# A state-space block on eight cores: chunk 1's Silu moved ahead of the last decays, its projections between the first steps, and a third pair of exponent banks

**Trace summary.** One profiled execution on the slowest core, in us unless ns is written; L12 is line 12 of the kernel. 1 busy time (PEld: TensorE's weight loads), 2 busy tenths in 40 slices (PEclk: granted clock), 3 DMA queues, 4 the chain that ended last, 5 costly groups with the idle time before them and its releaser, 6 DMA issues.

```text
span 199.8 us, 2230 instructions; the slowest of 8 cores (183.3 to 199.8 us)
## 1 busy us (share of the span) xinstructions
PE 182.8 (91%) x674; PEld 75.1 (38%) x674; DVE 142.7 (71%) x251; ACT 115.1 (58%) x164; POOL 129.4 (65%) x136
## 2 busy tenths in 40 slices
PE   7888999998999869995899799978999999998994
PEld 2232344443334313331232232215444634543694
DVE  1698599832999962658467866799992999994600
ACT  2514256837999469661736546778748466440470
POOL 3198937896999689991999900006982799981000
PEclk9996788888888865688568888885588888899999
DMA  4893069940299800000999400000000000000001
GB/s 82 227 225 111 13 74 307 281 182 3 40 223 251 337 2 3 0 0 0 203 295 162 183 0 0 0 3 0 0 0 2 2 2 0 0 0 3 0 0 52
DMA packets 8868, 16.33 MB, mean 82 GB/s; under 512 B 1268, under 2 KB 5112, under 8 KB 8856
## 3 DMA queue, kind: packets, MB, share of 16 engines
q1 hardware_dynamic: 8856, 16.19, 31.3%
HBM read 15.79 MB, written 0.39 MB: 81 GB/s over the span
## 4 chain that ended last, share of the span: by engine, by line
PE 46%; ACT 4%; issue 1%; DVE 0%; ACTq 0%
PE stage_ps L1150 16%; PE da_ps L1111 10%; PE stage_ps L1127 6%; PE ab_ps L1157 2%; PE da_ps L1307 1%; PE stage_ps L1148 1%; ACT da_ps L522 1%; PE stage_ps L1136 1%; ACT xn L510 1%; PE ab_ps L1314 1%; PE stage_ps L1314 1%; PE ab_ps L1031 1%; PE ab_ps L1258 1%; ACT dt_first L528 1%; PE ab_ps L1246 1%
## 5 line engine op out<-in xcount | busy, mean ns | idle before, releaser
L440 POOL TENSOR_TENSOR own_d<-dtu,own_d 128x512 f32<-128x512 f32 x32 | 39.4, 1269 | 2.7 <-DVE part L778 2.7
L428 POOL TENSOR_TENSOR own_d<-dtu,brep 128x512 f32<-128x512 f32 x28 | 34.6, 1272 | 6.7 <-DMA brep<-bc_scratch 5.0
L1111 PE MATMUL da_ps<-diag_a,dt_pair 32*128 32x512 f32 x128 | 30.0, 824 | 5.9 <-ACT h_all L510 3.2
L510 ACT ACTIVATE xn<-da_ps 128x1024 f32<-128x1024 f32 x22 | 21.9, 1021 | 11.8 <-PE da_ps L1111 11.8
L451 POOL TENSOR_TENSOR xn<-xn,brep 128x512 f32<-128x512 f32 x10 | 12.4, 1266 | 23.6 <-DVE xn L820 23.6
L522 ACT ACTIVATE da_ps<-log_odd,cols 128x512 f32<-128x512 f32 x32 | 21.5, 686 | 10.7 <-DVE xn L820 4.4
L502 ACT ACTIVATE da_ps<-dt_first,cols 128x512 f32<-128x512 f32 x32 | 20.9, 681 | 9.4 <-DVE part L778 5.5
L778 DVE CUSTOM_DVE_ANT_0 da_ps<-da_ps,own_d 128x512 f32<-128x512 f32 x30 | 20.2, 708 | 7.7 <-ACT da_ps L502 7.0
L1026 PE MATMUL ab_ps<-h_all,wconv 128*128 128x512 f32 x40 | 21.0, 680 | 0.0
L1111 PEld LDWEIGHTS da_ps<-diag_a,dt_pair 32*128 32x128 f32 x128 | 9.6, 231 | 21.0 <-ACT h_all L510 8.4
L1150 PE MATMUL stage_ps<-xn,ident 128*128 128x512 f32 x24 | 13.0, 675 | 0.0
(11 more groups left out here) (233 smaller groups left out, 319.0 us busy)
## 6 DMA issues: line engine op xcount, KB each, us to landing
brep<-bc_scratch SPq DMA_DIRECT2D x15, 512.0 KB, 11.7
own_d<-bc_scratch SPq DMA_DIRECT2D x8, 512.0 KB, 11.7
front_a<-in_x SPq DMA_DIRECT2D x2, 256.0 KB, 5.5
front_a<-in_convw_t SPq DMA_DIRECT2D x1, 512.0 KB, 6.2
x_late<-in_x SPq DMA_DIRECT2D x2, 256.0 KB, 7.8
w<-in_w_t SPq DMA_DIRECT2D x2, 256.0 KB
brep<-bc_scratch SPq DMA_DIRECT2D x2, 256.0 KB, 6.7
win<-in_win_t SPq DMA_DIRECT2D x1, 256.0 KB, 4.3
```

Source lines behind the costliest of these rows:

```text
L428: pool.tensor_tensor(drive[:, i % RING, :], dtu[0][:, half, :], brep[:, n, :], ALU.mult).then_inc(S["drive_pool"], 1)
L440: pool.tensor_tensor(own_d[:, i, :], dtu[OWN][:, half, :], own_d[:, NSTATE + n, :], ALU.mult).then_inc(S["own_drive"], 1)
L510: act.activation(e_places[q % E_RING], step_banks[step_slot(q)], ACT.Exp).then_inc(S["e_done"], 1)
L1111: last = pe.matmul(step_banks[step_slot(q)][:, k, :], dt_pair[rows, half, first:first + P], diag_a[rows, half * NSTATE:(half + 1) * NSTATE ...
```

**Old kernel.**

- median of 3 runs: 201.41 us (201.03 to 202.01)
- the profiled execution: 201.62 us, span of its slowest core 199.8 us
- spans of the cores: 183.3 to 199.8 us
- granted TensorE clock, core 6 (profiled) and core 2: 0.807 and 0.952
- TensorE (PE) busy: 182.8 us (91%)
- VectorE (DVE) busy: 142.7 us (71%)
- GpSimd (POOL) busy: 129.4 us (65%)
- ScalarE (ACT) busy: 115.1 us (58%)

**Task.**

```python
h = layernorm(x) * (1 + ca) + sa                 # modulation from c @ wmod
xi, z = split(h @ W_in.T)                        # 2 x 256 channels
u = silu(causal_conv4(xi) + conv_b)
Bmat, Cmat = split(u @ W_x.T)                    # 16 states each
dt = softplus(u @ W_dt.T + b_dt)
A = -exp(A_log)
# per token, channel and state:
s = exp(dt * A) * s + dt * Bmat * u              # scan over 2,048 tokens
y = sum_n(s * Cmat) + D * u
x = x + ga * ((y * silu(z)) @ W_out.T)
h = layernorm(x) * (1 + cb) + sb
out = x + gb * (gelu(h @ binarize(w1).T + b1) @ binarize(w2).T + b2)
```

**Change tried.** Chunk 1's Silu pass moves from step 2 to ahead of decay 28 (the 29th). Its projections go between the first two steps and into group 1, its copy of B and C to step 0, its softplus to steps 1 and 4, VectorE's part of it to steps 2 and 5, the spans from step 8 to step 12. From step 6 the exponents rotate over three pairs of banks; the third pair holds the bank that took every other load of the transposed drive, so all four loads now use bank_y. GpSimd takes the product with the spans at its 25th own drive instead of its 17th.

```diff
--- before.py
+++ after.py
@@ -46,7 +46,8 @@
 HALF_STEPS = STEPS // HALF
 LOADS = HALF * 2
 LOAD_STEPS = STEPS // LOADS
-LOAD_AT = (None, 3, 6, 10)
+EARLY = 6
+LAST_SILU_AT = 28
 E_RING = 3
 S_RING = 14
 DVE_PRODUCTS = (29, 31)
@@ -183,8 +184,7 @@
         y_banks = (bank_y, bank_c)
         xt_banks = (bank_b, da_ps[:, 1, :], bank_b, bank_y)
         x_banks = ((bank_a, bank_b), (bank_b, bank_a), (bank_a, bank_b), (bank_y, bank_c))
-        step_banks = (da_ps[:, 0:2, :], da_ps[:, 2:4, :])
-        load_banks = (bank_y, bank_b, bank_y, bank_b)
+        step_banks = (da_ps[:, 0:2, :], da_ps[:, 2:4, :], ab_ps[:])
         spread_banks = (da_ps[:, 2, :], da_ps[:, 3, :])
         da_banks = [da_ps[:, k, :] for k in range(DA_BANKS)]
 
@@ -259,7 +259,11 @@
 
         def step_slot(q):
 
-            return (q + 1) % 2
+            return (q + 1) % 2 if q < EARLY else (1, 0, 2)[(q - EARLY) % 3]
+
+        def step_before(q):
+
+            return max((p for p in range(q) if step_slot(p) == step_slot(q)), default=None)
 
         def step_parts(q):
 
@@ -433,7 +437,7 @@
                 half, n = divmod(i, NSTATE)
                 if n == 0:
                     pool.wait_ge(S["dtu_done"], made(OWN, half))
-                if i == NSTATE:
+                if i == NSTATE + 8:
                     pool.wait_ge(S["span_done"], 1)
                     pool.tensor_tensor(old[:], span[:], part[:], ALU.mult).then_inc(S["old_done"], 1)
                 pool.wait_ge(own_b_full[n // PER_BLOCK], 16)
@@ -538,6 +542,12 @@
                 act.wait_ge(S["dtu_done"], made(OWN, half))
                 act.activation(dt_own[:, half, :], dt_banks[OWN][half], ACT.Copy).then_inc(S["own_dt"], 1)
 
+            def last_silu():
+
+                act.preload_act_table_set(SILU_TABLE)
+                silu_x(1)
+                act.preload_act_table_set(EXP_LN_TABLE)
+
             def beside_first(i):
 
                 if i == 2:
@@ -549,6 +559,8 @@
                     silu_x(2)
                     silu_x(OWN)
                     act.preload_act_table_set(EXP_LN_TABLE)
+                if i == LAST_SILU_AT:
+                    last_silu()
                 if i in KEEP_AT:
                     keep_own_dt(KEEP_AT.index(i))
                 for c in (OWN, 2):
@@ -558,12 +570,6 @@
                         soft_exp(c, SOFT_AT[c].index(i))
                         soft_log(c, SOFT_AT[c].index(i), 1)
 
-            def last_silu():
-
-                act.preload_act_table_set(SILU_TABLE)
-                silu_x(1)
-                act.preload_act_table_set(EXP_LN_TABLE)
-
             def silu_gate():
 
                 act.preload_act_table_set(SILU_TABLE)
@@ -582,16 +588,14 @@
 
             def beside_steps(q):
 
+                if q == 0:
+                    bc_copy(1)
+                if q in (1, 4):
+                    soft_exp(1, q // 4)
+                    soft_log(1, q // 4, 1)
                 if q == 2:
-                    last_silu()
-                if q == 3:
-                    bc_copy(1)
-                if q in (4, 6):
-                    soft_exp(1, (q - 4) // 2)
-                    soft_log(1, (q - 4) // 2, 1)
-                if q == 4:
                     copy_b()
-                if q == 8:
+                if q == 12:
                     prior_span()
                 if q == HALF_STEPS + 4:
                     copy_sums(0)
@@ -787,7 +791,7 @@
                 if g >= 2:
                     dve.wait_ge(S["o_sums"], g - 1)
                 pair = slice(blk * P + pr * 2 * STRIP, blk * P + (pr + 1) * 2 * STRIP)
-                d = load_banks[q // LOAD_STEPS][:, pair].rearrange("p (j d) -> p j d", j=2)
+                d = bank_y[:, pair].rearrange("p (j d) -> p j d", j=2)
                 dve.tensor_tensor(x_places[g % 2][:, 2 * pr:2 * pr + 2, :].rearrange("p j (n d) -> p j n d", n=NSTATE),
                                   e_places[q % E_RING].rearrange("p j (n d) -> p j n d", n=NSTATE),
                                   d.unsqueeze(2).to_broadcast([P, 2, NSTATE, STRIP]), ALU.mult).then_inc(S["x_done"], 1)
@@ -896,10 +900,10 @@
 
             def beside_steps(q):
 
-                if q in (4, 8):
-                    front_dt(1, (q - 4) // 4)
-                    front_dtu(1, (q - 4) // 4)
-                    suffix_sums(1, (q - 4) // 4)
+                if q in (2, 5):
+                    front_dt(1, q // 4)
+                    front_dtu(1, q // 4)
+                    suffix_sums(1, q // 4)
                 if q == HALF_STEPS + 4:
                     carry_states(0)
 
@@ -1083,35 +1087,35 @@
                 half, c, _ = GROUPS[k * LOAD_STEPS // HALF]
                 if k == 0:
                     pe.wait_ge(S["suffix_part"], HALF)
-                elif k == 1:
-                    pe.wait_ge(S["suffix_done"], HALF + 1)
                 else:
-                    pe.wait_ge(S["x_done"], (k - 1) * LOAD_STEPS)
+                    pe.wait_ge(S["x_done"], k * LOAD_STEPS)
                 for t in range(TT):
-                    last = pe.transpose(load_banks[k][:, t * P:(t + 1) * P], dtu[c][:, half, t * P:(t + 1) * P], ident[:])
+                    last = pe.transpose(bank_y[:, t * P:(t + 1) * P], dtu[c][:, half, t * P:(t + 1) * P], ident[:])
                 last.then_inc(S["d_load"], 1)
 
-            def step_group(g):
-
+            def step_mm(q):
+
+                g = q // HALF
                 half, c, blk = GROUPS[g]
-                if g == 0:
+                if q == 0:
                     pe.wait_ge(S["diag_a_r"], 1)
                     pe.wait_ge(S["suffix_part"], HALF)
                 if (c, blk) == (1, 0):
                     pe.wait_ge(S["suffix_done"], HALF + half + 1)
                 first = 1 + (c - 1) * CH + blk * P
-                for q in (HALF * g, HALF * g + 1):
-                    if q < 2:
-                        pe.wait_ge(S["part_done"], (TILES - DA_BANKS, TILES)[q])
-                    else:
-                        pe.wait_ge(S["e_done"], q - 1)
-                    for k in range(2):
-                        j = 2 * (q % HALF) + k
-                        rows = slice(j * STRIP, (j + 1) * STRIP)
-                        last = pe.matmul(step_banks[step_slot(q)][:, k, :], dt_pair[rows, half, first:first + P],
-                                         diag_a[rows, half * NSTATE:(half + 1) * NSTATE, :].rearrange("p n d -> p (n d)"),
-                                         start=True, stop=True)
-                    last.then_inc(S["step_mm"], 1)
+                if q < 2:
+                    pe.wait_ge(S["part_done"], (TILES - DA_BANKS, TILES)[q])
+                elif step_before(q) is not None:
+                    pe.wait_ge(S["e_done"], step_before(q) + 1)
+                else:
+                    pe.wait_ge(S["suffix_done"], HALF * 2)
+                for k in range(2):
+                    j = 2 * (q % HALF) + k
+                    rows = slice(j * STRIP, (j + 1) * STRIP)
+                    last = pe.matmul(step_banks[step_slot(q)][:, k, :], dt_pair[rows, half, first:first + P],
+                                     diag_a[rows, half * NSTATE:(half + 1) * NSTATE, :].rearrange("p n d -> p (n d)"),
+                                     start=True, stop=True)
+                last.then_inc(S["step_mm"], 1)
 
             def sum_group(g):
 
@@ -1214,19 +1218,21 @@
                 proj_dt(c, 1)
             in_x(1)
             load_d(0)
-            for g in range(len(GROUPS)):
-                if g == 2:
-                    proj_bc(1)
-                    proj_dt(1, 0)
-                    turn_b()
-                step_group(g)
+            proj_bc(1)
+            step_mm(0)
+            proj_dt(1, 0)
+            step_mm(1)
+            turn_b()
+            for g in range(1, len(GROUPS)):
+                for q in (HALF * g, HALF * g + 1):
+                    step_mm(q)
                 if g >= 2:
                     sum_group(g - 2)
                     if g - 2 == HALF_GROUPS - 1:
                         turn_sums(0)
-                if g in LOAD_AT:
-                    load_d(LOAD_AT.index(g))
-                if g == 2:
+                if HALF * g % LOAD_STEPS == 0:
+                    load_d(HALF * g // LOAD_STEPS)
+                if g == 1:
                     proj_dt(1, 1)
             for g in (len(GROUPS) - 2, len(GROUPS) - 1):
                 sum_group(g)
```

**Forecast.** No engine is full in the steps; VectorE sets the pace after the last reduction. Product 8 gains 5 us, the steps behind it net 3, so scans begin about 8 us earlier; less 1 us for slower matmuls: 194.4 us, range 191.0 to 198.8.

**After the run.** Faster: a run takes 4.4% less time than it did.

The changed kernel takes 192.94 us (4 runs, 192.14 to 193.47) against 201.71 us for the kernel before (4 runs, 201.03 to 202.47): a ratio of 0.956 (95% interval 0.951 to 0.961), 8.8 us faster. The profiled execution took 193.47 us; its slowest core is core 0, with a span of 191.7 us.

A forecast was written before the change was run, and what follows sets the result against it.

The forecast's parts named there:

- The mechanism at step 8 and behind it: Step 8: ScalarE stands 4.35 us for chunk 1's last suffix sum, TensorE 3.24 us behind it, then eight matmuls take 2.99 us.
- the wait of 4.35 us: Step 8 before the change: ScalarE stands 4.35 us for chunk 1's last suffix sum.
- a cost of 2.1 us in the last reductions: Ahead of decay 28: one more Silu (0.6 us) and table load (1.28 us); last reduction near 72.9 instead of 70.8 us.
- VectorE's shorter queue: After the last reduction: nine products of about 1.2 us, two chunk-1 passes of about 2.7 us, plus 1.5 and 1.3 us.
- Product 8: VectorE's product for step 8: would end near 92 us against 97.1 before, 5 us gained.
- The stretch from product 8 to the own scans: Steps behind product 8: net 3 us gained, so the own scans begin about 8 us earlier.
- The slow matmuls behind the gap: TensorE behind step 8's gap: missing the gap saves about 2.5 us of slow matmuls.
- blocks of 2.04 and 1.56 us: Later step blocks: third pair brings every other block from 2.04 towards 1.56 us, 2.4 us over five blocks.
- The waits for the single bank: Transposed drive's loads: the single bank gives back about 1 us at each of two later loads.
- The end of the kernel: Taken off the 8 us gain: 1 us for slower matmuls between the first steps.
- The slower rival: Steps: late Silu and single bank expose waits on every load, clock stays lower; about 203 us; slower given 0.06.

**Why the prediction was right, and where its terms missed.**

The forecast was 194.4 us (191.0 to 198.8), 7 us under before; the kernel took 192.94 us, 8.8 us under it. The mechanism at step 8 and behind it was the forecast one; the low clock between the first steps, which the change takes away, I had not seen. Two terms missed in opposite ways: the steps behind product 8 gained 3.0 us more than I gave them, and the end lost 1.7 us more. That the number came out 1.5 us off is in part luck. The clean comparison of stages is one core of each kernel with the same history of the clock, 0.81 from 29 to 188 us before and from 30 us to the end after, and chunk 1's convolution ending at 64.2 and 64.1 us. Their spans are 198.3 and 189.8 us.

**The main cause.** The new order of chunk 1's work takes TensorE's waits out of the steps, and the lower clock that followed them. Before, on that core, TensorE waited 3.23 us at step 8 behind a ScalarE that stood 4.35 us for a suffix sum that only its spans (two Exps of 16 columns) needed; TensorE's granted clock was 0.50 (the 1.2 GHz level) from 94 to 98 us, where a block of sums took 1.94 us instead of 1.26. It was 0.50 from 70 to 76 us too, where a step block of four matmuls took 2.08 us instead of 1.34: that began behind waits of 1.38 us for the last reductions and 0.96 us for an exponent, and went on beside the Silu pass, behind which VectorE waited 3.70 us for the exponent of step 2. After, the clock stays at 0.81 from 64 to 120 us. It does so on seven of the eight cores, and on all eight the stretch from product 8 to the first own scan takes 32.4 us, against 37.6 to 38.7 us on the eight cores of two traces of the kernel before that had 0.81. The new order with the old two pairs of banks took 194.24 us against 200.92 us for the kernel before on that chip: 6.7 us, three quarters of the gain. The third pair of banks adds about 2 us on top (2.8 us less behind product 8, 0.9 us more ahead of it). Alone, with all else as before, it took 197.36 us, 3.6 us less, as it also shortens TensorE's wait at step 8 (1.40 us).

**The later spans** alone (the two Exps at step 12 instead of step 8) took 197.23 us, 3.7 us under the 200.92 us of before. The gains of the parts overlap and must not be added up. I had named the wait of 4.35 us but counted the spans' move and the earlier softplus as one thing.

**The Silu and the projections must move together.** I priced the early Silu as a cost of 2.1 us in the last reductions, to be earned back by VectorE's shorter queue. The cost was right: the last reduction came 5.6 us behind the end of chunk 1's convolution instead of 3.6. That the early projections fill TensorE's waits was not in my sum. With the Silu pass alone moved ahead of decay 28 the kernel took 203.51 us, 2.4 us more than before (201.09): TensorE waited 3.46 us for the later reductions and worked from 70 to 80 us at 0.50, with the projections still behind step 3. With all of the change except that pass, which stood behind the last decay, it took 197.76 us: TensorE stood 4.43 us for the Silu, and four projection matmuls took 3.78 us at the lower clock instead of 2.39. Together they put the projections, whose operands are ready, into the time in which TensorE used to wait for the last reductions.

**Product 8** (VectorE's ninth, for step 8) was to end 5 us earlier. It ended at 87.9 instead of 93.1 us: 5.2 us (7.2 us less behind the last reduction, 2.0 us lost before it). This step held.

**The stretch from product 8 to the own scans** was the term that I sized wrongly: 3 us net, measured 6.0 (38.4 to 32.4 us). The slow matmuls behind the gap were worth about what I gave them: with the new order and two pairs the stretch took 35.2 us, 3.2 us less. But I took only the difference between blocks of 2.04 and 1.56 us, five times. With the third pair every group of two steps fell from 2.9 to 2.5 us, as blocks of 1.56 us shrank to 1.35 as well, and the stretch fell by another 2.8 us. The waits for the single bank came as foreseen (0.84 us at a load, for 1 us in the sum), but waits of 0.8 us for the exponents and the sums stood there before, so they cost nothing new.

**The end of the kernel** was to cost 1 us, for slower matmuls between the first steps. Those did not come; instead the own chunk's stage, from the first scan to the last product with C, took 46.9 instead of 45.6 us (granted clock 0.51 from 122 to 126 us) and the part behind the last product with C 22.6 instead of 21.2 us. In the two executions compared the reduced clock of 0.81 comes at the same time, and before it goes at 188 us. The kernel before still has 10 us to run at 1.00 then; the kernel after has ended on that core. So 2.7 us were lost again. Of these the 1.3 us of the own stage are not surely the change's: on the cores at 0.81 that stage takes 44.3 to 46.7 us before and 44.5 to 47.1 us after, and it is over 44.5 us only where TensorE's clock falls to 0.50 as the stage begins, on four of eight cores before and on seven of eight after. The sum of the stages is 2.0 - 7.2 - 6.0 + 1.3 + 1.4 = -8.5 us, the difference of the two spans.

The first trace of before would have misled here: its slowest core had the reduced clock from 14 to 173 us and ran the last part in 18.1 us, so that the scans seem to start 13 us earlier for a gain of 8.1 us in the span. A second trace of the same kernel had it from 29 to 188 us and 21.2 us for that part: 3.1 of the 4.5 us of that loss are the clock's history in the kernel before, and not the change.

The slower rival, at 203 us, was waits for the Silu and for the single bank at every load, with a clock that stays at its lower level through the steps. It did not come: the clock stayed at 0.81 there, and a load cost 0.84 us. The 203.51 us of the early Silu without early projections are near it only in the number: the banks are the old ones there.

Two statements of the Trainium skill bear on this. "TensorE: Matmul & The Clock Gate", Part 1, says that an idle TensorE is put back to 1.2 GHz and that activity releases it; the traces agree, with 0.50 in or behind waits of 3.2 to 4.4 us, and in the kernel before also behind several shorter ones between 65 and 70 us. Its note on a peak-current limiter says that dense matmuls on three cores of a die take the whole die to 13/16 of the clock. The 0.81 agrees, but the whole die does not: in the first trace of before cores 0, 1, 6 and 7 had it, and cores 2, 3, 4 and 5 stood at 1.00 outside their stretches of 0.50; here the measurement decides.

What stays open: why all eight cores had 0.81 in the four executions of the changed kernel, where most executions of the other kernels had it on two to six cores. It comes there at about 29 us, ahead of the first instruction that the change moves, the Silu's table load at 61 us. How the changed kernel does without it was not measured, nor was the kernel before, which had it on at least one pair in all 15 executions of the later runs. The new order with two pairs had one execution without it, at 180.69 us, and in its trace six cores at 0.93 to 1.00 in the mean have spans of 172.9 to 184.1 us, where such cores of the kernel before have 183.3 to 191.1 us. The earlier softplus and copy of B and C were moved only together with the rest, so their share is not known. Core by core the gain stands: the spans of the 32 cores of the changed kernel have a median of 189.4 us, all with the 0.81, against 197.9 us for the 22 cores of the kernel before that had it in seven executions.

**What to carry to other kernels.**

An engine with program order waits for everything in front of the next useful instruction, so ask of each small instruction (here two Exps of 16 columns) what it waits for and who really needs it; moving it behind four more steps was worth 3.7 us. Moving work earlier on one engine can pay only when its consumer on the next engine is moved into the hole too: half of such a move cost 2.4 us here, and the whole of it gained. And a wait of TensorE of some 3 us is priced with the slow matmuls behind it: without this one, the stretch behind product 8 took 34.9 instead of 38.4 us.

**What the runs showed of the hardware.**

- The granted clock of 0.81 comes and goes by pairs of neighbouring cores (0 and 1, 2 and 3, and so on), not by dies: the spans-later kernel had cores 0 to 5 at 0.95 to 0.96 and cores 6 and 7 at 0.83 and 0.82 in the mean.
- It lasted about as long in the executions traced: 14 to 173 us on core 0 of the first trace of before, 29 to 188 us on core 0 of the second, 30 us to the end at 189.8 us on core 6 of the kernel after. A kernel that ends sooner spends a greater part of its end in it.
- A core that has it is about 10 us slower in the kernel before (seven executions: a median of 197.9 us on 22 cores that had it, and 187.4 us on 34 that did not), and about 16 us with the new order and two pairs of banks (191.6 us on 20 cores, 175.9 us on 28). The part behind the last product with C takes 22.6 us at 0.81 throughout (the kernel after) and 17.0 us at 1.00.
- A short wait of TensorE does not always bring 0.50: with the third pair alone a wait of 1.40 us at step 8 did on four cores of one execution, and did not on the other four.
